# Sorting an edge list by target on one core: scattered writes from GpSimd beside the one-hot products, the second sort spread through a neighbour sum, 280 router chunks

### What does this kernel compute?

```python
def _sage_mean(h, src, dst, W_self, W_neigh, b, n_nodes):
    msg = h[src]
    agg = jax.ops.segment_sum(msg, dst, num_segments=n_nodes)
    deg = jax.ops.segment_sum(jnp.ones_like(dst, dtype=h.dtype), dst, num_segments=n_nodes)
    return h @ W_self.T + (agg / jnp.clip(deg, 1.0)[:, None]) @ W_neigh.T + b

x = x + _L0_gnn_ref(_layernorm(x), src, dst, ...)       # two SAGE steps
x = x + _L0_ffn_ref(_layernorm(x)[None], ...)[0]
x = x + _L1_gnn_ref(_layernorm(x), edge_index, ...)     # two attention steps on the same edges
x = x + _L1_ffn_ref(_layernorm(x)[None], ..., L1_ffn_edge_index)[0]   # routed by the router edges
```

### Which lines change?

The graph's placing is split: 290 columns go on by one-hots, and 110 are written by GpSimd with one indirect DMA a column (125 pairs of 8 bytes, source and place + 1) into a table in DRAM that was zeroed during `find_slots`; the table is read back and added to the one-hots' result. In `find_slots` of the graph the reduction over the 25 tiles becomes 25 accumulating TensorE products with the identity, each released by one share from DVE; the one-hot is f16. The router's `find_slots` is cut in six pieces that run on DVE between turns 2, 5, 8, 11, 14 and 17 of the 26 turns of the first SAGE sum (with the reduction on DVE as before, and its scratch in `c.x`, which is loaded again afterwards); its placing moves from the first SAGE sum into the second. The router has 280 chunks (70 quads) in place of 288 (72), with 24 expert steps for 5 quads in place of 14 for 3.

```diff
+    need = (edges[0] * edges[1] + BUCKETS * (P - 1)) // P
+    return -(-need // group) * group
+GRAPH_CHUNKS = chunks_of(GRAPH_EDGES, RING)
+ROUTER_CHUNKS = chunks_of(ROUTER_EDGES, QUAD)
+WRITTEN = 110
...
+            dve.wait_ge(self.c.loaded.sem, self.c.loaded.base)
+            v.did(nv.tensor_tensor(out.src[:, 0:chunks], out.src[:, 0:chunks], written[:, :, 0], ALU.add))
+            v.did(nv.tensor_tensor(out.place[:, 0:chunks], out.place[:, 0:chunks], written[:, :, 1], ALU.add))
...
-                    v.did(nv.scalar_tensor_tensor(oh[:, b], pre[:, b], tot[0:E, 6, bass.ds(i * 5 + u, 1)], oh[:, b], ALU.add, ALU.mult))
-            v.do(nv.tensor_reduce(slot[:, :], oh[:, :].rearrange("p (b j) -> p j b", b=BUCKETS), AX.X, ALU.add))
+            for b in range(BUCKETS):
+                at = slice(b * J, b * J + J)
+                v.did(nv.scalar_tensor_tensor(pre[:, at], pre[:, at], tot[0:E, 6, b:b + 1], oh[:, at], ALU.add, ALU.mult))
...
+    def slots(self, pe):
+        for b in range(BUCKETS):
+            pe.wait_ge(c.dve_step.sem, self.shares_at + b + 1)
+            ins = nc.tensor.matmul(self.slotp, c.ident[0:E, 0:E], self.pre[:, b * J:b * J + J], start=(b == 0), stop=(b == BUCKETS - 1))
+        ins.then_inc(c.prefixes.sem, 1)
...
+        @block.gpsimd
+        def _(pool):
+            for j in range(WRITTEN):
+                nc.gpsimd.indirect_dma_start(
+                    out=spots_dram, out_offset=bass.IndirectOffsetOnAxis(ap=placing.cell[:, j:j + 1], axis=0),
+                    in_=placing.pair[:, j, :], in_offset=None).then_inc(c.scattered, 16)
+        @block.sync
+        def _(sp):
+            sp.wait_ge(c.scattered, 16 * WRITTEN)
+            sp.dma_start(written[:, :, :], spots_dram.rearrange("(p k) f -> p k f", p=P)).then_inc(c.loaded.sem, 16)
...
-            with dve.Fori(0, turns) as i:
+            cuts = [0] + ([2 + 3 * piece for piece in range(Finding.PIECES)] if finding else []) + [turns]
+            for piece, (lo, hi) in enumerate(zip(cuts, cuts[1:])):
+                with dve.Fori(lo, hi) as i:
...
+                if hi < turns:
+                    finding.vector(dve, v, piece)
...
+                sp.wait_ge(c.dve_step.sem, finding.searched)
+                sp.dma_start(c.x[:, :, :].rearrange("p t f -> p (t f)"), lent).then_inc(c.loaded.sem, 16)
...
-RATE = (14, 3)
+RATE = (24, 5)
...
-        find_slots(nc, c, ins["rdst"], ins["rsrc"], router, rslots)
-        layer_stats(nc, c)
-        weighted_rows(nc, c)
-        sage(nc, c, ins, 1, slots, router, rslots)
-    sage(nc, c, ins, 2, slots)
+    layer_stats(nc, c)
+    weighted_rows(nc, c)
...
+            sage(nc, c, ins, 1, slots, find=(router, rslots, tensors, ins["rdst"], ins["rsrc"], ins["x"]))
+        with onehot_tensors(nc, "router", ROUTER_EDGES, ROUTER_CHUNKS) as tensors:
+            router.where, router.left, router.right = tensors
+            sage(nc, c, ins, 2, slots, router, rslots)
```

More of the change, by code:

```diff
@@ L57, in __init__, with chunks_of @@
         self.sums = width + (1 if heads == 1 else heads)
[L60 to L67, removed]
+def chunks_of(edges, group):
+    need = (edges[0] * edges[1] + BUCKETS * (P - 1)) // P
[3 more added lines that the diff above has]
+WRITTEN = 110
 SIDE_STEPS = 10
@@ L266, in placing_tensors, with sorted_tensors, onehot_tensors @@
 @contextmanager
-def placing_tensors(nc, name, edges, chunks, steps):
+def sorted_tensors(nc, name, edges, steps, written=0):
+    E = edges[0]
+    with (
+        nc.sbuf_tensor(f"{name}_field", [E, 2, steps], F32) as field, nc.sbuf_tensor(f"{name}_spot", [E, 2, steps], F32) as spot,
+        nc.sbuf_tensor(f"{name}_pair", [E, max(written, 1), 2], F32) as pair, nc.sbuf_tensor(f"{name}_cell", [E, max(written, 1)], I32) as cell,
+    ):
+        yield field, spot, pair if written else None, cell
+@contextmanager
+def onehot_tensors(nc, name, edges, chunks):
     E, n = edges[0], Placing.SLOTS
     with (
-        nc.sbuf_tensor(f"{name}_field", [E, 2, steps], F32) as field, nc.sbuf_tensor(f"{name}_spot", [E, 2, steps], F32) as spot,
         nc.sbuf_tensor(f"{name}_where", [E, n, P], F16) as where, nc.sbuf_tensor(f"{name}_left", [E, n, 2, P], F16) as left,
@@ L274, in placing_tensors @@
     ):
[L275 to L306, removed]
@@ new lines, in onehot_tensors, with __init__, load, vector @@
+        yield where, left, right
+class Finding:
+    PIECES = 6
+    def __init__(self, nc, c, placing, out, tensors, banks):
+        self.nc, self.c, self.placing, self.out = nc, c, placing, out
+        self.di, self.si, self.hi, self.slot, self.ti, self.tj, self.oh, self.pre, self.tot, self.toti, self.begun = tensors
+        E, J, chunks = placing.E, placing.J, placing.chunks
+        self.basep, self.ahead = banks[:, 0, 0:64], banks[0:1, 0, 64:64 + chunks]
+        self.slotp = banks[0:E, 1, 0:J] if banks.shape[1] > 1 else None
+        self.counts_at, self.prefix_at, self.loaded_at = c.totals.base + 1, c.prefixes.base + 1, c.loaded.base + 32
+    def load(self, sp, dst, src):
+        sp.dma_start(self.di[:, :], dst).then_inc(self.c.loaded.sem, 16)
+        sp.dma_start(self.si[:, :], src).then_inc(self.c.loaded.sem, 16)
+    def vector(self, dve, v, piece):
+        nc, c, placing, out, nv = self.nc, self.c, self.placing, self.out, self.nc.vector
+        E, J, chunks, field, spot, n = placing.E, placing.J, placing.chunks, placing.field, placing.spot, placing.by_columns
+        di, si, hi, slot, ti, tj, oh, pre, tot, toti, begun = (self.di, self.si, self.hi, self.slot, self.ti, self.tj, self.oh,
+                                                               self.pre, self.tot, self.toti, self.begun)
+        oh3, pre3 = (x[:, :].rearrange("p (b j) -> p b j", b=BUCKETS) for x in (oh, pre))
+        if piece == 0:
@@ L341, in _ @@
             v.do(nv.tensor_scalar(tot[0:E, 6, 0:BUCKETS], tot[0:E, 6, 0:BUCKETS], -1.0, None, ALU.add))
[L343 to L346, removed]
-                    v.did(nv.scalar_tensor_tensor(oh[:, b], pre[:, b], tot[0:E, 6, bass.ds(i * 5 + u, 1)], oh[:, b], ALU.add, ALU.mult))
-                v.leave()
-            v.wait()
-            v.do(nv.tensor_reduce(slot[:, :], oh[:, :].rearrange("p (b j) -> p j b", b=BUCKETS), AX.X, ALU.add))
[L351 to L355, removed]
+        if piece == 3:
+            self.shares_at = v.at + v.n
+            for b in range(BUCKETS):
+                at = slice(b * J, b * J + J)
+                v.did(nv.scalar_tensor_tensor(pre[:, at], pre[:, at], tot[0:E, 6, b:b + 1], oh[:, at], ALU.add, ALU.mult))
             v.do(nv.tensor_tensor(tot[0:BUCKETS, 0, 0:BUCKETS], tot[0:BUCKETS, 5, 0:BUCKETS], c.ident[0:BUCKETS, 0:BUCKETS], ALU.mult))
@@ L361, in _ @@
             v.did(nv.memset(out.tile[:, QUAD + chunks:], 0))
-            dve.wait_ge(c.prefixes.sem, prefix_at + 1)
-            v.did(nv.tensor_scalar(out.tile[:, QUAD:QUAD + chunks], ahead[:, 0:chunks], -1.0, None, ALU.add))
+        if piece == 4:
+            if self.slotp is None:
+                v.wait()
+                v.do(nv.tensor_reduce(slot[:, :], pre[:, :].rearrange("p (b j) -> p j b", b=BUCKETS), AX.X, ALU.add))
+                v.do(nv.tensor_copy(ti[:, :], slot[:, :]))
+            else:
+                dve.wait_ge(c.prefixes.sem, self.prefix_at + 1)
+                v.do(nv.tensor_copy(ti[:, :], self.slotp))
+            self.searched = v.at + v.n
+            v.do(nv.tensor_scalar(tj[:, :], ti[:, :], P - 1, None, ALU.bitwise_and))
+            v.did(nv.tensor_copy(spot[:, 0, 0:n], tj[:, 0:n]))
+            v.do(nv.tensor_scalar(ti[:, :], ti[:, :], 7, None, ALU.arith_shift_right))
+            v.did(nv.tensor_copy(spot[:, 1, 0:n], ti[:, 0:n]))
+            if placing.pair is not None:
+                v.did(nv.scalar_tensor_tensor(placing.cell[:, :], tj[:, n:J], float(chunks), ti[:, n:J], ALU.mult, ALU.add))
@@ new lines, in vector, with bases @@
+        if piece == 5:
+            dve.wait_ge(c.prefixes.sem, self.prefix_at + (1 if self.slotp is None else 2))
+            v.did(nv.tensor_scalar(out.tile[:, QUAD:QUAD + chunks], self.ahead, -1.0, None, ALU.add))
+    def bases(self, pe):
+        nc, c, E = self.nc, self.c, self.placing.E
+        pe.wait_ge(c.totals.sem, self.counts_at)
+        nc.tensor.matmul(self.basep[:, 0:BUCKETS], c.lower[0:E, :], self.tot[0:E, 1, 0:BUCKETS], start=True, stop=True)
+        nc.tensor.matmul(self.basep[:, 32:32 + BUCKETS], c.ones[0:E, :], self.tot[0:E, 1, 0:BUCKETS], start=True,
+                         stop=True).then_inc(c.prefixes.sem, 1)
@@ new lines, in slots, with begins @@
+    def slots(self, pe):
+        nc, c, E, J = self.nc, self.c, self.placing.E, self.placing.J
+        for b in range(BUCKETS):
+            pe.wait_ge(c.dve_step.sem, self.shares_at + b + 1)
+            ins = nc.tensor.matmul(self.slotp, c.ident[0:E, 0:E], self.pre[:, b * J:b * J + J], start=(b == 0), stop=(b == BUCKETS - 1))
+        ins.then_inc(c.prefixes.sem, 1)
+    def begins(self, pe):
```

(143 more changed lines are left out.)

24 lines of the change are left out of this document (16 added, 8 removed).

### What does the profiler show before the change?

One profiled execution on the slowest core, in us unless ns is written; L12 is line 12 of the kernel. 1 busy time (PEld: TensorE's weight loads), 2 busy tenths in 40 slices (PEclk: granted clock), 3 DMA queues, 4 the chain that ended last, 5 costly groups with the idle time before them and its releaser, 6 DMA issues. The chain is left out here.

```text
span 3538.0 us, 56485 instructions
## 1 busy us (share of the span) xinstructions
PE 2629.4 (74%) x11553; PEld 1805.8 (51%) x11554; DVE 2506.5 (71%) x8772; ACT 945.7 (27%) x2739; POOL 1926.7 (54%) x2025
## 2 busy tenths in 40 slices
PE   0993477777677777789777887876878885488888
PEld 0221344444443434354556666665666664477777
DVE  8998777777655555479567777766676666677777
ACT  0993333333200000011133333324111112222224
POOL 0000577777377777500027777764777774177773
PEclk9997799999777787699888888877888887599999
DMA  1000333333433333500013444442333334111123
GB/s 69 0 0 3 115 107 107 106 106 107 89 106 106 105 106 106 96 0 0 1 62 110 111 111 111 111 88 68 108 107 107 107 107 71 31 41 37 26 13 77
DMA packets 120535, 268.92 MB, mean 76 GB/s; under 512 B 37738, under 2 KB 63140, under 8 KB 119972
## 3 DMA queue, kind: packets, MB, share of 16 engines
q0 software_dynamic: 89088, 229.12, 26.2%
q1 hardware_dynamic: 31268, 37.70, 3.2%
HBM read 245.57 MB, written 21.13 MB: 75 GB/s over the span
## 5 line engine op out<-in xcount | busy, mean ns | idle before, releaser
L663 POOL DMA_INDIRECT g<-table_dram,graph_src x832 | 790.5, 950 | 682.3 <-SPq L641 429.5
L723 PE MATMUL sum<-g,oh 128*128 128x257 f32 x1664 | 656.5, 491 | 286.4 <-issue 89.4
L1111 PE MATMUL sum<-g,oh 128*128 128x260 f32 (+1 forms) x1664 | 568.7, 501 | 217.6 <-DVE oh L1038 109.0
L682 DVE TENSOR_TENSOR acc<-acc,sum 128x257 f32 x832 | 352.5, 424 | 381.0 <-PE sum L723 359.9
L723 PEld LDWEIGHTS sum<-g,oh 128*128 128x128 f32 x1664 | 305.4, 223 | 577.5 <-issue 270.3
L1111 PEld LDWEIGHTS sum<-g,oh 128*128 128x128 f32 x1664 | 393.7, 248 | 335.4 <-DVE oh L1038 133.0
L987 POOL DMA_INDIRECT g<-heads_dram,graph_src x416 | 404.7, 973 | 131.9 <-issue 90.2
L987 POOL DMA_INDIRECT g<-head_dram,graph_src x416 | 403.7, 971 | 131.2 <-issue 97.2
L1006 DVE TENSOR_TENSOR acc<-acc,sum 128x260 f32 (+1 forms) x832 | 352.7, 424 | 31.4 <-PE sum L1111 10.7
L1154 POOL DMA_INDIRECT g<-router_dram,router_src x288 | 272.4, 946 | 99.0 <-issue 77.3
L1087 PEld LDWEIGHTS look<-edm,ohT 128*128 128x128 f32 x1664 | 247.8, 215 | 33.7 <-issue 14.4
(11 more groups left out here) (395 smaller groups left out, 4085.7 us busy)
## 6 DMA issues: line engine op xcount, KB each, us to landing
g<-table_dram,graph_src POOLq DMA_INDIRECT x832, 2.8
table_dram<-table SPq DMA_DIRECT2D x26, 260.0 KB, 2.3
g<-heads_dram,graph_src POOLq DMA_INDIRECT x416, 2.8
g<-head_dram,graph_src POOLq DMA_INDIRECT x416, 2.8
g<-router_dram,router_src POOLq DMA_INDIRECT x288, 2.3
w<-in_w SPq DMA_DIRECT2D x8, 512.0 KB
heads_dram<-table SPq DMA_DIRECT2D x13, 272.0 KB, 2.2
head_dram<-table SPq DMA_DIRECT2D x13, 261.0 KB, 2.5
```

Source lines behind the costliest of these rows:

```text
L663: nc.gpsimd.indirect_dma_start(out=g[:, k % RING, :], out_offset=None, in_=c.dram, in_offset=bass.IndirectOffsetOnAxis(ap=slots.src[:, k:k ...
L682: nv.tensor_tensor(at, at, total[:, u % 4, 0:W], ALU.add).then_inc(c.added.sem, 1)
L723: nc.tensor.matmul(total[:, u % 4, 0:W], oh[:, u, :], g[:, u, 0:W], start=True, stop=True).then_inc(c.summed.sem, 1)
L1111: nc.tensor.matmul(total[:, u, 0:W], oh[:, k % RING, :], g[:, k % RING, 0:W], start=True, stop=True).then_inc(c.summed.sem, 1)
```

### How long did it take before?

| | us |
|---|---|
| time, median of 3 | 3541.52 |
| lowest, highest | 3538.92, 3544.32 |
| the profiled execution's own time | 3539.96 |
| its span in the profile | 3538.0 |
| busy: PE, DVE, POOL, ACT | 2629.4, 2506.5, 1926.7, 945.7 |
| slots of the graph's edges found (DVE) | 7 to 87 |
| graph's edges placed (one-hot products) | 88 to 302 |
| slots of the router's edges found (DVE) | 303 to 356 |
| gathers of the first SAGE sum begin | 382.6 |

### What was predicted before the run?

Each changed place had its own limit: ScalarE for placing, GpSimd's rate for both SAGE sums, the gathers' rate for the router's attention. 53 + 9 + 54 - 6 + 7 = 117 from 3541.5 gave about 3425 us, range 3405 to 3455.

### Faster or slower?

Run time went down by 2.3%.

| | before | after |
|---|---|---|
| time, median (lowest to highest), us | 3540.22 (3538.22 to 3544.32) | 3460.88 (3459.21 to 3463.09) |
| span of the profiled execution, us | 3538.0 | 3461.3 |
| graph's edges placed, from the first one-hot to the next block, us | 87.8 to 302.8 = 215.1 | 74.9 to 255.1 = 180.2 |
| first gather of the first SAGE sum | 382.6 | 281.0 |
| first gather of the second SAGE sum | 955.2 | 876.9 |

The ratio is 0.9774, 95% interval 0.9762 to 0.9786: 79 us less, where 117 were forecast. The table already shows where part of the rest went. The first sum starts 101.6 us earlier, the second only 78.3 us earlier, so the first sum with its products took 23.3 us longer (595.9 us from first gather to first gather, against 572.6).

A forecast was written before the change was run, and what follows sets the result against it.

The forecast's parts named there:

- The router's search off the serial path: Router's search, from 302.8 to 356.6 us with DVE alone, leaves the serial path: 54 us gained.
- What it costs inside the first sum: First SAGE sum: DVE's pauses nearly all hidden, GpSimd 16 chunks ahead; 6 us charged with split loops and x's reload.
- Placing: Graph's edges: ScalarE sets the end, 156 us for 290 columns; GpSimd's 110 columns, 136 us, end first; gain 53 us.
- the 4 us held back for shared memory: Placing: 290 columns need 152 us of ScalarE; 156 taken, since DVE and ACT share memory with GpSimd.
- strongest risk: Placing: 8-byte scatters under DVE's f16 one-hots far dearer than gathers; at 2.7 us each, kernel about 3570 us; slower 0.03.
- The graph's search: Graph's search: the 16.9 us reduction goes, TensorE's sums trail DVE's shares by perhaps 8 us; gain 9 us.
- The second sum: Second SAGE sum: the side work costs what it cost in the first sum, nothing.
- The router's 8 chunks: Router's attention goes at the gathers' rate, 81 in 100 us; 8 fewer worth up to 9.9 us, 7 us taken.

### Why the forecast had the direction and missed the size

The forecast was 3425 us, 117 us faster, with a range of 3405 to 3455; the kernel took 3460.9 us. The direction and the largest gain were right. Three terms of the sum were wrong by more than 5 us, and they make up the difference. The one that had the mechanism wrong is the first sum: GpSimd's gathers stall under DVE instructions that read both operands from SBUF. The search inside the sum cost 24.6 us where 6 were charged, and 18.0 of them came back when the second operand of two such instructions was read from PSUM.

**What made the kernel faster.** About 102 us of serial work ahead of the first SAGE sum went: 13 us of the search for the graph edges' slots, 35 of their placing, 54 of the search for the router's slots. The first sum's gathers begin at 281.0 us in place of 382.6. Of that, 78.3 us are left when the second sum begins, and 77 at the end.

**The router's search off the serial path: 54 us, as forecast.** It took 54.1 us of DVE alone before (302.8 us to the next block at 356.9). With only this search put back ahead of the first sum, the sum began 52.6 us later and the kernel took 3487.6 us.

**What it costs inside the first sum: 6 us forecast, 24.6 measured.** The 24.6 us are the sum's 595.9 us against 571.3 in the run with the search put back ahead. The step was that GpSimd would go on gathering while DVE searched, 16 chunks ahead, and TensorE catch up afterwards. The first half failed for the instructions whose two operands both lie in SBUF. Single gathers took 7.1, 14.0 and 7.2 us in place of 0.95, under a 6.8 us comparison, a 13.5 us scan and a 10.0 us run of multiplies. It held for the 10.9 us reduction, which has one operand: gathers kept coming every 1.25 us. With the second operands of the comparison and the scan read from PSUM the kernel took 3444.6 us and that stage was 18.0 us shorter, 577.9 us. The second half held: the pauses of DVE were as long as ever in that run, and of the 6.6 us still above 571.3 the one gather left stalled makes 6.3. So the cause is where the operands lie, and neither the pause of DVE nor the loops cut around it. The Trainium skill says so in "SBUF — State Buffer", section "Who interferes with whom": "A DVE instruction with two SBUF inputs contends with a GpSimd instruction that reads SBUF". These traces agree, with the 14.0 us gather under a 13.5 us scan. The same section holds that `tensor_tensor` was not seen to stall DMAs issued from GpSimd; for the indirect ones here it did, 7.1 us under a 6.8 us `tensor_tensor`, and the measurement decides.

What misled me was a fair-looking test: GpSimd started 81 and 80 DMAs in 100 us with DVE 73% and 54% busy, so I took DVE's load to be harmless. But DVE's instructions in those stretches hardly ever read two operands from SBUF. In the additions to the sum one operand is in PSUM, and the one-hots are made from one tensor. The first stretch has no instruction with two, the second five, of 0.42 us each. The trace of before does show the stall where there are such instructions. In the second SAGE sum a gather that met one of the five took 1.15 us:

```profile
1147.30 0.42 DVE L1376 TENSOR_TENSOR x<-x,table  x1
```

```profile
1147.38 1.15 POOL L663 DMA_INDIRECT g<-table_dram,graph_src  x1 [0.30 <-issue]
```

And at the start of the first attention step four gathers took 1.5 to 1.9 us while DVE ran four products of 1.9 us with both operands in SBUF:

```profile
1842.41 7.30 DVE L942 TENSOR_TENSOR acc<-table,self 128x1664 f32<-128x1664 f32 x4
```

```profile
1843.23 1.89 POOL L987 DMA_INDIRECT g<-heads_dram,graph_src  x1 [0.30 <-issue]
1845.42 1.50 POOL L987 DMA_INDIRECT g<-heads_dram,graph_src  x1 [0.30 <-issue]
```

So the stall could have been read before the change, from rows that the prediction did not use.

**Placing: 53 us forecast, 35 measured.** ScalarE's side came out as forecast: 152.5 us for 290 columns at 385 ns an instruction, as before, so the 4 us held back for shared memory were not needed; the one-hots were done at 231 us. The scatters did not come out. I gave them a gather's 1.24 us each from start to start, and they took 1.58, so GpSimd ended at 249 us and DVE waited 21.9 us for the table. The stretch was forecast at 158 us and took 180.2; part of that 22 us is hidden in the gain, since the forecast took the stretch before as 211 us, where it is 215.1. With 100 written columns in place of 110 the kernel took 3449.6 us, so it was the scatters that set the end of placing. The reason is the count of rows: the graph's edges lie in 125 partitions, and the gathers that I priced by have 128. Padding each scatter to 128 rows took the median from 1.22 to 0.96 us, placing down to 157.8 us (from 215.1, a gain of 57), and the kernel to 3442.2 us. Turning the scatters into gathers of 125 rows changed nothing (3462.9 us in a single execution, 1.24 us each), so it is not the direction that costs. The prediction had named a dearer scatter as its strongest risk, with 15 us lost at 1.5 us each, but for the 8-byte pairs and a busy DVE; with 128 rows the pairs were of 8 bytes still and DVE's one-hots the same, so neither is the reason. The Trainium skill has a rule that fits, in "DMA: Bandwidth & Descriptors", section "Why a DMA increments its semaphore by 16 and not by 1": a transfer is spread over the largest number of engines, up to 16, that divides the slowest dimension on both of its sides, so 128 rows go to 16 and 125 to 5. The trace agrees. Each scatter has 32 packets in both kernels, 16 of them of 4 bytes. With 128 rows the other 16 have 64 bytes each, 8 rows of 8 bytes. With 125 rows 5 have 200 bytes, 25 rows of 8 bytes, and 11 have 100 bytes, and what these hold is not shown. From 90 to 220 us the scatters' packets took 7.8% of the 16 engines' time with 125 rows and 2.0% with 128, though more scatters fell into that stretch. That the uneven split is also why GpSimd's own part is dearer was not tested apart.

**The graph's search: 9 us forecast, 13 measured.** The reduction of 16.9 us went. In its place DVE waits for TensorE's 25 sums and goes on 6.4 us after its own last share, less than the 8 us that I charged. Small steps of DVE that stood behind the reduction now run in that wait.

**The second sum: nothing forecast, nothing measured.** From its first gather to the router's first it is 2126.4 us before and after, although this stretch now carries the router's placing.

**The router's 8 chunks: 7 us forecast, 1.6 lost.** The step was that the last layer's attention goes at GpSimd's rate. I took 81 gathers in 100 us for the stage's limit from its first window, in which GpSimd was still running ahead; the next two windows of the same stage have 78 and 79. With only the 288 chunks and their pace of expert steps put back the kernel took 3460.9 us, no difference within the intervals, and the stretch 455.3 us against 458.0, so GpSimd's rate is not the limit. TensorE probably is, 398 of 456 us busy at a granted clock of 0.98, with the same 336 expert steps over fewer quads; its waits for DVE in that stretch were not tested.

The first sum cost 18 us more than forecast, the placing gained 18 less and the router's chunks 9 less, 45 together; the graph's search gained 4 more. That makes 41 us, against the 38 (by the medians) to 40 (by the profiled spans) by which the forecast was off.

### What carries over to other kernels?

Work that is moved from a serial stretch into another's slack is hidden only if it does not take something that the other stage's own limiter needs. Ask where the operands of each moved instruction lie, not only what share of the time an engine is busy: here the second operand of two instructions, read from PSUM, was worth 16 us. A test that such work is harmless has to contain instructions of the same kind. And price a DMA by one of the same shape, the count of rows included: three useless rows made each scatter a fifth cheaper. When a stage seems bound by one engine, read its later windows too, since in the first an engine may still be running ahead.

### What did the runs show of the hardware that I had not expected?

- An indirect DMA of GpSimd that met a DVE instruction with both operands in SBUF lasted until that instruction's end: 14.0 us under a 13.5 us scan, 7.1 us under a 6.8 us comparison. With the second operand in PSUM, or under a reduction with one operand, it took 0.95 us as elsewhere. Reading that operand from PSUM made DVE no slower (13.48 us both ways).
- Multiplies of 0.4 us each with their operands in SBUF, 25 in a row, stalled it also: two gathers that began among them took 0.95 and 1.21 us, and the next 7.22, ending 0.8 us after the last multiply.
- A scatter with 125 rows of 8 bytes takes 1.22 us of GpSimd in the median, a gather with 125 such rows 1.24; a scatter with 128 rows of 8 bytes takes 0.96 us, a gather with 128 rows of 1040 bytes 0.95.
